# A graph network layer on eight cores: frequency 0 multiplied by channel halves, message sums ahead of the blend, the reset gate's tanh ahead of the candidate's in the first step

## The diff under test

Three orders are changed; the arithmetic is the same.

1. Frequency 0: ScalarE and VectorE round the early rows of frequency 0, then the last pair's rows by channel half, and only then the early rows of frequency 1. TensorE multiplies channel half 0 of frequency 0 once that half is rounded, then half 1; before, it waited for both halves and for frequency 1.
2. Steps 1 and 2: VectorE takes the first spectra's low part, the message sums and the messages' low part ahead of `blend(0)` instead of behind it.
3. Step 0: ScalarE takes `gate_tanh(1)` ahead of `candidate(0)`, and VectorE makes the constant rows (`bias_rows`) behind `blend(0)` instead of ahead of `reset_and_sum(0)`.

```diff
             act.wait_ge(rows.s_s, KT * (PAIRS - 1))
-            for f in range(2):
+            def first_high(f):
                 to, of = first_rows(0, f)
                 act.activation(to, of, ACT.Copy).then_inc(s_hh_first, 1)
+
+            first_high(0)
             for k in range(KT):
                 act.wait_ge(rows.s_f, KT * (PAIRS - 1) + k + 1)
                 for b in range(2):
                     to, of = last_pair(0, k)
                     act.activation(to[:, b], of[:, b], ACT.Copy).then_inc(s_hh_first, 1)
+            first_high(1)
             for k in range(KT):
 
-                act.wait_ge(s_hl_first, 2 + 2 * (k + 1))
+                act.wait_ge(s_hl_first, 1 + 2 * (k + 1))
                 rows.spectrum(act, PAIRS - 1, k)
...
                     if g == 0:
                         z_tanh(0)
+                        gate_tanh(1)
                     candidate(0)
...
-                if now:
+                if now and g > 0:
                     gate_tanh(1)
...
-            for f in range(2):
-                dve.wait_ge(s_hh_first, f + 1)
+            def first_low(f):
                 (to, of), (high, _) = first_rows(1, f), first_rows(0, f)
                 dve.tensor_tensor(to, of, high.bitcast(F32), ALU.subtract).then_inc(s_hl_first, 1)
+
+            dve.wait_ge(s_hh_first, 1)
+            first_low(0)
             for k in range(KT):
-                dve.wait_ge(s_hh_first, 2 + 2 * (k + 1))
+                dve.wait_ge(s_hh_first, 1 + 2 * (k + 1))
                 (to, of), (high, _) = last_pair(1, k), last_pair(0, k)
                 for b in range(2):
                     dve.tensor_tensor(to[:, b], of[:, b], high[:, b].bitcast(F32), ALU.subtract).then_inc(s_hl_first, 1)
+            dve.wait_ge(s_hh_first, 2 * (KT + 1))
+            first_low(1)
...
-                if g == 0:
-                    bias_rows()
                 if now:
                     reset_and_sum(0)
...
-                if now:
-                    blend(0)
                 if ahead and g >= 1:
                     spectra_low(g + 1, 0)
                     message_sums(g + 1)
                     messages_low(g + 1)
+                if now:
+                    blend(0)
+                if g == 0:
+                    bias_rows()
...
+            def first_multiply():
+                pe.wait_ge(rows.s_th, OGROUPS)
+                pe.wait_ge(rows.s_tl, OGROUPS)
+                for k in range(KT):
+                    pe.wait_ge(s_hh_first, 1 + 2 * (k + 1))
+                    for r_ in range(2):
+                        for m in range(2):
+                            product_term(0, r_, 0, m, k, start=k == m == 0, stop=False)
+                    pe.wait_ge(s_hl_first, 1 + 2 * (k + 1))
+                    for r_ in range(2):
+                        mm = product_term(0, r_, 1, 0, k, start=False, stop=k == KT - 1)
+                mm.then_inc(s_mm, 1)
```

More of the change, by code:

```diff
@@ L1565, in row_parts, with product_term @@
                 return [p[:, k, :] for p in pair_]
+            def product_term(f, r_, l, m, k, **flags):
+                bank_ = (a_banks, b_banks)[r_][f % 2]
+                parts = slice(r_, r_ + 1) if f == 0 else slice(0, 2)
+                cut = slice(k * FREQ_ROWS + 2 * f + parts.start, k * FREQ_ROWS + 2 * f + parts.stop)
+                return nc.tensor.matmul(bank_[:, parts], hf[f % 2][l][:, k, r_, :], weights[m][:, cut, 0:D], **flags)
+            def first_multiply():
[10 more added lines that the diff above has]
+                mm.then_inc(s_mm, 1)
@@ L1567, in multiply @@
             def multiply(f):
-                if f == 0:
-                    pe.wait_ge(rows.s_th, OGROUPS)
-                    pe.wait_ge(s_hh_first, 6)
+                if f == 1:
+                    pe.wait_ge(s_hh_first, 2 * (KT + 1))
                 wait(pe, s_hh, f - 1)
                 wait(pe, s_y, 2 * (f - 1))
-                for r_, bank_ in ((0, a_banks[f % 2]), (1, b_banks[f % 2])):
-                    parts = slice(r_, r_ + 1) if f == 0 else slice(0, 2)
+                for r_ in range(2):
@@ L1576, in multiply @@
                     j = 0
                     for l, m in ((0, 0), (0, 1), (1, 0)):
-                        if (f, r_, m) == (0, 0, 1):
-                            pe.wait_ge(rows.s_tl, OGROUPS)
                         if (r_, l) == (0, 1):
-                            if f == 0:
-                                pe.wait_ge(s_hl_first, 6)
+                            if f == 1:
+                                pe.wait_ge(s_hl_first, 2 * (KT + 1))
                             wait(pe, s_hl, f - 1)
@@ L1585, in multiply @@
                         for k in range(KT):
-                            cut = slice(k * FREQ_ROWS + 2 * f + parts.start, k * FREQ_ROWS + 2 * f + parts.stop)
-                            mm = nc.tensor.matmul(bank_[:, parts], hf[f % 2][l][:, k, r_, :], weights[m][:, cut, 0:D], start=j == 0, stop=j == 5)
+                            mm = product_term(f, r_, l, m, k, start=j == 0, stop=j == 5)
                             j += 1
@@ L1649, in _ @@
             for f in range(FREQS):
-                multiply(f)
+                if f == 0:
+                    first_multiply()
+                else:
+                    multiply(f)
                 if f == MEAN_TURN:
```

## The computation

```python
# x: (128, 128, 256), adj: (128, 128, 128), per batch of 128 nodes
h = relu(bn1(conv1(xc)));  x_conv = relu(bn2(conv2_17taps(h)) + xc)
A = exp(-dist(x @ w_se.T + b_se)) * adj
x_nmp = A @ relu(x @ w_msg.T + b_msg)
gi = concat(x_conv, x_nmp) @ w_ih.T + b_ih;  gh = x @ w_hh.T + b_hh
r = sigmoid(gi_r + gh_r);  z = sigmoid(gi_z + gh_z)
n = tanh(gi_n + r * gh_n);  u = (1 - z) * n + z * x
x = layernorm(x + u)
x = layernorm(x + adj @ (x @ weight) + bias)
```

## Where the time went without the edit

| | before |
|---|---|
| measured time | 279.51 us (279.49 to 280.5) |
| the profiled execution's own time | 279.55 us |
| its span, slowest core (core 3) | 277.7 us |
| spans of the eight cores | 275.0 to 277.7 us |
| TensorE matmul busy | 262.0 us (94%) |
| VectorE busy | 202.2 us (73%) |
| ScalarE busy | 148.1 us (53%) |
| GpSimd busy | 87.3 us (31%) |
| granted TensorE clock, core 3 | 0.996 |

### One profiled run, no edit

The page is one execution under the profiler, slowest core; times in us unless marked ns, Lnnn a source line. Parts: engine busy times, 40 slices in busy tenths (PEclk is TensorE's granted clock), DMA queues, the critical chain, the costliest instruction groups (busy, mean ns, idle before and its releaser), DMA issues.

```text
span 277.7 us, 4249 instructions; the slowest of 8 cores (275.0 to 277.7 us)
## 1 busy us (share of the span) xinstructions
PE 262.0 (94%) x1520; PEld 228.2 (82%) x1520; DVE 202.2 (73%) x440; ACT 148.1 (53%) x266; POOL 87.3 (31%) x95
## 2 busy tenths in 40 slices
PE   8698999999999999997989999999999999999972
PEld 8487999997888788875868888888887888898971
DVE  0885777843538675964864979686999859998884
ACT  2465888875347664625755542748242754233463
POOL 2236666802658354010000027100084100290420
PEclk9999999999999999999999999999999999999998
DMA  5884445003878553283310040220400300003202
GB/s 112 235 208 97 129 138 142 32 0 87 233 236 214 173 138 128 88 210 120 117 39 0 0 151 2 76 77 2 143 8 0 115 1 0 4 1 113 77 1 76
DMA packets 18697, 25.84 MB, mean 93 GB/s; under 512 B 2036, under 2 KB 11892, under 8 KB 18676
## 3 DMA queue, kind: packets, MB, share of 16 engines
q1 hardware_dynamic: 18532, 25.44, 32.1%
q10 hardware_dynamic: 144, 0.13, 0.1%
HBM read 19.27 MB, written 6.29 MB: 92 GB/s over the span
## 4 chain that ended last, share of the span: by engine, by line
PE 65%; DVE 15%; DMA 7%; ACT 5%; issue 4%; SPq 2%; POOL 1%; DVEq 0%; ACTq 0%; POOLq 0%
PE gl_gate L1549 22%; PE gl_gate L1587 10%; PE gl_work L1549 10%; PE gl_work L482 5%; PE gl_work L1587 4%; DMA tr_x<-xT 3%; PE gl_work L496 3%; DMA gl_spectra_in<-products_f 3%; PE gl_gate L482 2%; PE gl_gate L463 2%; PE gl_work L1631 1%; PE gl_work L463 1%; DVE gl_u L1390 1%; DVE gl_x L1493 1%; PE gl_work L1644 1%
## 5 line engine op out<-in xcount | busy, mean ns | idle before, releaser
L922 POOL TENSOR_TENSOR gl_rstd<-gl_moments,gl_eps 128x4 f32<-128x4 f32 x3 | 1.7, 556 | 84.3 <-DVE gl_moments L1402 84.3
L753 POOL TENSOR_TENSOR hf_low<-spectra,hf_high 128x512 fp32r<-128x512 f32 x14 | 19.3, 1383 | 24.6 <-ACT hf_high L943 24.6
L323 POOL TENSOR_TENSOR tr_taps_low<-tr_taps,tr_taps_high 128x512 fp32r<-128x512 f32 (+1 forms) x11 | 17.0, 1553 | 13.8 <-DVE tr_taps_high L423 13.8
L379 DVE TENSOR_TENSOR taps_spectrum_low<-gl_work,taps_spectrum_high 128x448 fp32r<-128x448 f32 x24 | 14.8, 622 | 5.7 <-ACT taps_spectrum_high L343 5.6
L1549 PE MATMUL gl_gate<-x_high,w_hh_high 128*128 128x512 f32 (+1 forms) x46 | 17.9, 389 | 0.0
L1549 PE MATMUL gl_gate<-gl_nmp_high,w_ih_high 128*128 128x512 f32 (+1 forms) x46 | 17.8, 386 | 0.0
L943 ACT ACTIVATE hf_high<-spectra 128x512 fp32r<-128x512 f32 x14 | 8.8, 631 | 16.5 <-PE gl_gate L1587 16.5
L1549 PE MATMUL gl_gate<-x_low,w_hh_high 128*128 128x512 f32 (+1 forms) x46 | 17.6, 382 | 0.0
L1549 PE MATMUL gl_gate<-x_high,w_hh_low 128*128 128x512 f32 (+1 forms) x46 | 17.5, 381 | 0.0
L1549 PE MATMUL gl_gate<-gl_nmp_high,w_ih_low 128*128 128x512 f32 (+1 forms) x46 | 17.5, 380 | 0.0
L1549 PE MATMUL gl_gate<-gl_xc_high,w_ih_low 128*128 128x512 f32 (+1 forms) x46 | 17.5, 380 | 0.0
(11 more groups left out here) (338 smaller groups left out, 888.9 us busy)
## 6 DMA issues: line engine op xcount, KB each, us to landing
products_f<-yf_out SPq DMA_DIRECT2D x16, 256.0 KB, 2.8
gl_spectra_in<-products_f SPq DMA_DIRECT2D x6, 512.0 KB, 3.7
tr_taps<-taps SPq DMA_DIRECT2D x7, 384.0 KB, 4.5
tr_taps<-taps SPq DMA_DIRECT2D x8, 256.0 KB, 4.2
tr_x<-xT SPq DMA_DIRECT2D x8, 256.0 KB, 4.4
x<-xT SPq DMA_DIRECT2D x4, 512.0 KB, 4.5
w_ih_raw<-w_ihT SPq DMA_DIRECT2D x4, 384.0 KB, 4.6
out<-gl_res SPq DMA_DIRECT2D x3, 512.0 KB, 2.9
```

The source lines that it names most:

```text
L323: pool.tensor_tensor(taps_low_in[q % 2][:, cut], taps_in[q % 2][:, cut], taps_high_in[:, cut].bitcast(F32), ALU.subtract).then_inc(s_il, 1)
L379: dve.tensor_tensor(weights_of(1, g), transformed(g), weights_of(0, g).bitcast(F32), ALU.subtract).then_inc(s_tl, 1)
L753: engine.tensor_tensor(hf[f % 2][1], spectra[:, :, 2 * f:2 * f + 2, :], hf[f % 2][0].bitcast(F32), ALU.subtract).then_inc(done, 1)
```

## Measured

The edit saved 1.3% of the run time.

The changed kernel took 276.47 us (median of 4 runs, 275.9 to 276.68) beside 279.56 us for the kernel before on the same chip (4 runs): 3.1 us less. The ratio of the two is 0.9873 with a 95% interval of 0.9847 to 0.9898.

A forecast was written before the change was run, and what follows sets the result against it. The prediction took TensorE, 94% busy, to bound the kernel almost everywhere. It summed 0.5 + 0.9 + 0.7 = 2.1 us off 279.51, with a little returning as short waits: 277.5 us, range 276.5 to 278.6 us.

The forecast's parts named there:

- The three terms: Savings in TensorE's waits: 0.5 us before the frequency products, 0.9 us in step 0, 0.7 us in steps 1 and 2.
- new short waits: On TensorE, a little of the 2.1 us saved may return as waits, giving 277.5 us.
- the hole of step 2: In step 2, TensorE's wait for the message sums; moving them ahead of the blend was estimated to save 0.3 us.
- TensorE is the bound, and a closed hole stays closed: TensorE, 94% busy, bounds the kernel almost everywhere; the 0.5 us won stays, as the following frequencies run without a gap.
- Frequency 0: forecast 0.5 us: Between row transforms and frequency products, rounding channel half 0 early fills 0.6 us without work; 0.5 us counted.
- The tanh in step 0: forecast 0.9 us: In step 0, reset gate 1's tanh ahead of the candidate ends the transform back's wait; about 0.9 us.
- harmless company: In step 0, the constant rows go to a place where VectorE is idle; no saving of their own was given.
- The message sums: forecast 0.7 us: In steps 1 and 2, sums ahead of the blend end before TensorE asks; 0.4 us plus an estimated 0.3 us.
- The blend ends 0.5 to 1 us later: In steps 1 and 2, the blend ends about that much later, but nothing on TensorE reads it until the next step.
- The feared way to a slower kernel: VectorE idles at the spectra's low part, later work slips 1.5 us in both steps, TensorE stalls: about 281.0 us; slower 0.04.

## Looking back

### Why the prediction was right in its kind and too small in its size

**The main cause.** The kernel got faster because three kinds of holes in TensorE's work are closed, four holes in all: ahead of the first product over frequencies, ahead of the second transform back in step 0, and ahead of the transform back in steps 1 and 2. The transform back turns the next group's spectra into rows. In step 0 it waited for ScalarE's tanh of reset gate 1, in steps 1 and 2 for VectorE's message sums. By the medians over the eight cores, TensorE's stretches around these places got shorter by 0.75, 1.09 and 1.25 us, together 3.09 us, and the time fell from 279.56 to 276.47 us. The other stretches that were read took as long as before (frequencies 1 to 15: 46.43 and 46.46 us; from step 3 to the end: 34.21 and 34.22 us). The part ahead of the products differs from core to core by up to 2.5 us in one execution, so the agreement to the hundredth is luck.

**Where the forecast was short.** It took 0.5, 0.9 and 0.7 us off, 2.1 in all, and gave 0.1 us back for new short waits. The three terms measured 0.25, 0.19 and 0.55 us more. Of this 0.41 us is one thing that the forecast put at nothing, TensorE's slower start behind a wait: 0.14 us in step 0, 0.12 in step 1 and 0.15 in step 2. The largest single error is the hole of step 2, estimated at 0.3 us without reading it, which measured 0.59 us.

**TensorE is the bound, and a closed hole stays closed: right.** With the order at frequency 0 changed alone, the other frequencies took 46.46 us against 46.43, so the lead wasn't lost behind it. With the message sums moved alone, the stretches of steps 1 and 2 were those of the full change (14.67 and 14.67 us ahead of the transforms back), and step 0 was that of before. By the stretches the three parts add up; the single times are too uncertain to show that.

**Frequency 0: forecast 0.5 us, measured 0.75 us.** The hole of 0.6 us between the starts was read rightly and closed whole. I took off 0.1 us because the low parts keep VectorE as long as before, but the wait for them in the middle of frequency 0 shrank too, and frequency 0 took 1.62 us instead of 1.74.

**The tanh in step 0: forecast 0.9 us, measured 1.09 us.** The mechanism was right: with the tanh ahead of the candidate the hole closed, 0.95 us. The term left out is TensorE's slower start behind a hole: the stretch from there to the next turn (TensorE's transposition of the updated rows, early in each step) took 17.75 us instead of 17.89. The forecast treated moving VectorE's constant rows (operands that are made once, in step 0) as harmless company. In fact either edit suffices: with the tanh moved alone the two transforms back were 1.36 us apart instead of 2.31, and with the constant rows moved alone they were 1.36 us apart too, since the candidate then waited 0.15 us for VectorE instead of 1.41 us and the tanh behind it ended in time. The hole had a chain of two links, the constant rows on VectorE and the order on ScalarE, and cutting either closed the hole.

**The message sums: forecast 0.7 us, measured 1.25 us. This is the step that failed.** That the sums were what TensorE waited for, and that they would come in time ahead of the blend, was right; the size was wrong. I gave step 1 0.4 us and step 2, unread, 0.3 us, and nothing to the slower starts. The trace of before had the second hole, and it was no smaller (timeline of step 2):

```profile
213.59 0.68 DVE L1243 TENSOR_TENSOR a<-gl_work,bmsg 128x512 f32<-128x512 f32 x1
...
214.32 0.50 PE L1549 MATMUL gl_work<-gl_yf_high,inv_high 128*128 128x512 f32 x1 [0.42 <-DVE a L1243]
```

The idle time of 0.42 us in brackets counts from the modelled end of the matmul before. By the cadence of the starts the hole is wider: the stretch ahead of this matmul went from 15.26 to 14.67 us, by 0.59 us, and the one in step 1 by 0.39 us (medians; on core 3, whose rows the forecast read, by 0.28 us). Both stretches run from the turn of the step to this matmul. The slower starts behind the two holes add 0.12 and 0.15 us.

**"The blend ends 0.5 to 1 us later": wrong, without effect on the time.** Counted from the turn of the same step and by the medians of eight cores, it ended 12.7 us behind the turn before and 16.9 us behind it now in step 1, and 12.9 and 16.2 us in step 2: 4.2 and 3.3 us later. The feared way to a slower kernel came true in its first half: VectorE idled 1.48 to 1.50 us ahead of the spectra's low part on six of eight cores in step 1 (0.80 us on the slowest core) and 1.50 us on all of them in step 2. Its second half didn't: with the message sums moved alone, TensorE's stretches behind the transforms back were 23.82 and 23.83 us and not above 23.97. On the slowest core VectorE still waits 1.75 us behind the late blend for ScalarE's next rounding. The 281.0 us given for that way also follow from none of its terms: two slips of 1.5 us on 277.5 us would be 280.5 us.

**Why the message sums had been late at all.** The prediction took the length of the blend (VectorE's update of the rows by the gate, four operations) as given. It was stretched: in step 1 its four operations took 0.79, 1.23, 1.22 and 1.41 us beside GpSimd's bias addition and the lines that GpSimd spreads for the distances, and 0.68 to 0.69 us each in the changed kernel, where they run when GpSimd is idle. In the kernel before with nothing changed but GpSimd's bias addition held back until the blend was done, the blend took 0.69 us an operation and TensorE's holes vanished just as well (14.67 and 14.67 us), though the stretches behind them grew from 23.96 to 24.21 us, since TensorE then waited for the late spread lines, and the kernel gained only 0.8 us (0.3 to 1.3). So the order of VectorE closed the holes, but the collision with GpSimd had made them. The Trainium skill says in its page "SBUF — State Buffer", section "Who interferes with whom", that a VectorE instruction with two SBUF inputs contends with a GpSimd instruction that reads SBUF, and that one with at most one SBUF input outside the two-port modes doesn't. The traces agree: the blend reads two tiles in SBUF and went from 0.68 to 1.23 us, while the message sums, which read a PSUM bank and one SBUF tile, took 0.68 us beside GpSimd's spread lines and beside its bias addition.

### What to carry to other kernels

Measure a hole of TensorE by the distance of two starts against the usual cadence, not by the idle time in brackets, and add the slower start behind it; then read every step of a loop and not only the first, since here the unread one was the larger (0.59 us against 0.39). Before an order is changed because an engine is late, look at the lengths of its operations: the blend at 1.23 us instead of 0.68 us was a collision with GpSimd, and here a work that reads PSUM kept its 0.68 us beside GpSimd where one that reads two SBUF tiles didn't. When two edits aim at one hole, try each alone: here either gave the full 1.09 us.

### What the runs showed of the hardware

**A wait of TensorE costs more than its idle time.** Behind a wait, the first matmul of 512 columns lasts 0.50 us by the profile instead of 0.39 (ends of matmuls are modelled), and its follower starts 0.33 us later instead of 0.23 (kernel before, timeline of step 0):

```profile
142.26 0.50 PE L1549 MATMUL gl_work<-gl_nmp_high,inv_high 128*128 128x512 f32 x1 [0.77 <-ACT gl_r L1059]
142.59 0.39 PE L1549 MATMUL gl_work<-gl_nmp_low,inv_high 128*128 128x512 f32 x1
142.82 0.40 PE L1549 MATMUL gl_work<-gl_nmp_high,inv_low 128*128 128x512 f32 x1
```

With some hundredths more over the next matmuls this makes 0.12 to 0.15 us for each of the three holes ahead of a transform back. It went where the hole went: with the tanh moved alone the stretch behind step 0's hole was 17.75 us and those behind the holes of steps 1 and 2 stayed at 23.97 and 23.95 us; with the message sums moved alone it was the other way round (17.88, and 23.82 and 23.83 us). The Trainium skill, page "TensorE: Matmul & The Clock Gate", section "Step-by-step: what each phase is for", says that in a stream the drain of one matmul overlaps the fill of the next, and that a single matmul can't hide its drain. The longer first matmul, 0.50 us against 0.39, agrees with that in kind; whether the drain also makes its follower start later is not shown here.

**Beside GpSimd, a two-input operation of VectorE nearly doubles.** 128x512 float32 took 0.68 us alone and 1.22 to 1.25 us beside GpSimd, in the blend of the kernel before and in the messages' low parts when GpSimd's work was shifted there. GpSimd stretches too: one of its bias additions took 0.74 us away from such operations and 1.19 us beside the blend, and its spread lines took 1.04 us with VectorE idle, 1.48 us beside the blend and 2.02 us beside the spectra's low part (128x1024, 1.21 us alone) on core 0 of the changed kernel. The traces look like turns and not like a shared slowing. On core 0 the low part had started 0.7 us ahead of the spread lines, and they ended 0.9 us after it, nearly their own length. On core 1 of the same run the spread lines started together with the low part and kept 1.05 us, and the low part took 2.13 us, which is about the two lengths one after the other. On core 2 only the message sums stood beside the spread lines, and both kept their length (0.68 to 0.69 and 1.04 us). No run was made to test the turns by themselves.

**Chips differ in the stretch of frequencies 1 to 15.** In the kernel before it took 46.4 us on seven cores of the first chip (46.95 on the eighth), at a granted clock of 1.00. In the kernel with the message sums moved alone it took 48.2 to 50.6 us on another chip, where the granted clock between 66 and 112 us was 0.87 and 0.88 on cores 0 and 3 and 0.94 on cores 4 and 7, with TensorE busy throughout on both chips. Over the whole execution cores 0 to 3 had a mean granted clock of about 0.973 there and cores 4 to 7 of about 0.985 (0.980 on core 7), and the kernel before took 283.13 us on it instead of 279.56. Why that chip grants less wasn't tried.
